# A graph attention layer: maximum turned at tile 18, rows copied at once, edge flags in bf16 cast by the storing DMA

**Profile.** The page is one execution under the profiler, slowest core; times in us unless marked ns, Lnnn a source line. Parts: engine busy times, 40 slices in busy tenths (PEclk is TensorE's granted clock), DMA queues, the critical chain, the costliest instruction groups (busy, mean ns, idle before and its releaser), DMA issues.

```text
span 1803.0 us, 29796 instructions
## 1 busy us (share of the span) xinstructions
PE 1465.1 (81%) x12132; PEld 562.3 (31%) x12272; DVE 1093.1 (61%) x1621; ACT 1186.6 (66%) x1153; POOL 420.1 (23%) x629
## 2 busy tenths in 40 slices
PE   5454674978797979797979797979788999989896
PEld 2111111212121212121212121212122226989896
DVE  7558685667677767866696678757876303222233
ACT  0454774877797969797979797979788994000000
POOL 2223233122313222323141324222331100000000
PEclk8677887998999989898989898989899999999998
DMA  8768595768787977788697959786975452978680
GB/s 202 176 125 184 120 235 98 163 126 203 132 169 133 231 130 158 134 204 157 129 173 184 174 120 195 171 167 124 208 143 124 122 132 39 382 256 279 226 283 19
DMA packets 124305, 303.29 MB, mean 168 GB/s; under 512 B 32561, under 2 KB 32625, under 8 KB 124041
## 3 DMA queue, kind: packets, MB, share of 16 engines
q0 software_dynamic: 64592, 210.93, 57.9%
q1 hardware_dynamic: 57273, 86.24, 15.1%
q10 hardware_dynamic: 2304, 4.20, 0.6%
HBM read 360.89 MB, written 75.56 MB: 242 GB/s over the span
## 4 chain that ended last, share of the span: by engine, by line
PE 33%; issue 28%; DVE 13%; DMA 11%; ACT 10%; POOL 4%; SPq 0%; POOLq 0%; DVEq 0%; ACTq 0%
PE ps L886 16%; DMA off<-rowst 10%; PE ps L889 9%; ACT prob L716 8%; PE ps L876 8%; DVE best L484 4%; POOL off L376 3%; DVE off L474 2%; DVE edge L478 2%; DVE top L522 1%; ACT ps L707 1%; POOL adjb L358 1%; PE ps L847 1%; POOL edges L381 1%; DMA ent<-ent_t 0%
## 5 line engine op out<-in xcount | busy, mean ns | idle before, releaser
L716 ACT ACTIVATE prob<-ps,t_lo 125x1024 f32<-125x1024 f32 x528 | 579.6, 1098 | 256.1 <-PE ps L876 256.1
L707 ACT ACTIVATE ps<-s_bc,t_hi 125x1024 f32<-125x1024 f32 x528 | 590.2, 1118 | 15.8
L886 PE MATMUL ps<-prob,ent 125*64 125x512 f32 x2112 | 589.9, 638 | 7.5 <-ACT denT L725 7.5
L876 PE MATMUL ps<-off,negrow 128*128 128x512 bf16 x916 | 299.6, 398 | 278.9 <-DMA off<-rowst 251.0
L381 POOL DMA_DIRECT2D edges<-edge x264 | 148.7, 563 | 965.8 <-DVE edge L478 947.0
L889 PE MATMUL ps<-prob,ones 125*32 125x256 f32 x4224 | 344.3, 398 | 0.0
L474 DVE TENSOR_SCALAR off<-adjb,code 125x1024 bf16<-125x1024 bf16 x528 | 235.7, 489 | 178.0 <-PE ps L876 177.7
L478 DVE TENSOR_SCALAR edge<-adjb 128x2048 fp8e4<-128x2048 bf16 x264 | 322.2, 1221 | 0.0
L484 DVE TENSOR_TENSOR best<-best,off 125x2048 bf16<-125x2048 bf16 x264 | 321.8, 1219 | 0.0
L938 PE MATMUL ps<-adjb,off 125*128 125x129 f16 x4224 | 247.4, 222 | 10.4 <-issue 5.5
L938 PEld LDWEIGHTS ps<-adjb,off 125*128 125x128 fp8e4 x4224 | 246.0, 99 | 10.8 <-issue 10.7
(11 more groups left out here) (117 smaller groups left out, 447.4 us busy)
## 6 DMA issues: line engine op xcount, KB each, us to landing
adjb<-adj_t POOLq DMA_DIRECT2D x264, 512.0 KB, 8.3
edges<-edge POOLq DMA_DIRECT2D x264, 256.0 KB, 5.6
off<-edges SPq DMA_DIRECT2D x88, 768.0 KB, 5.4
s_bc<-s_row SPq DMA_DIRECT2D x8, 512.0 KB, 8.3
off<-rowst POOLq DMA_DIRECT2D x56, 48.0 KB, 9.8
ent<-ent_t SPq DMA_DIRECT2D x1, 2112.0 KB, 8.9
x_d<-x SPq DMA_DIRECT2D x8, 260.0 KB, 15.8
xs<-x_t SPq DMA_DIRECT2D x8, 256.0 KB, 16.0
```

The lines of the kernel that those rows point to most:

```text
L707: A.activation(score[g % 2][0:J], s_bc[0:J, b % 2, :], ACT.Relu, bias=t_hi[0:J, jt:jt + 1]).then_inc(relu_in, 1)
L716: A.activation(prob[0:J, g % PROBS, :], score[g % 2][0:J], ACT.Exp, bias=t_lo[0:J, jt:jt + 1]).then_inc(prob_in, 1)
L876: ins = M(score[g % 2][:, h * HALF:(h + 1) * HALF], negrow[:, :], off[:, at + h * HALF:at + (h + 1) * HALF], start=False, stop=True, skip_ ...
L886: M(ps[h * F:(h + 1) * F, 4, :], ent[0:J, jt, :], pr[:, h * HALF:(h + 1) * HALF], start=fresh, stop=True, skip_group_check=True)
```

**Old kernel.**

- median of 3 runs: 1805.97 us (1804.43 to 1806.9)
- profiled execution's own time: 1804.86 us
- its span: 1803.0 us, 29796 instructions
- TensorE busy: 1465.1 us (81%)
- VectorE busy: 1093.1 us (61%)
- ScalarE busy: 1186.6 us (66%)
- GpSimd busy: 420.1 us (23%)
- `off` pass of VectorE, 1024 elements (L474): 489 ns
- edge store, issue to landing, median: 5.6 us
- last exponential of layer 0: about 1515 us

**Reference program.**

```python
# layer 0, N = 8192 nodes, 64 features
scores = (x @ W @ a1)[:, None] + (ent @ W @ a2)[None, :]
e = where(scores > 0, scores, 0.2 * scores)
e = where(adj > 0, e, -9e15)
x1 = layernorm(x + elu(softmax(e, axis=1) @ ent + x))
# layer 1
a = (adj == 1); deg = a.sum(axis=1, keepdims=True)
out = layernorm(x1 + concatenate([a @ x1 / deg, x1]) @ weight + bias)
```

**Modification.** The maximum of the next unit is turned at tile 18 of the running one (it was 10 tiles before its end, 22 or 24), its parts at tile 21; in block 0 they are turned 6 and 4 tiles before the end instead of 3 and 1. GpSimd copies the bias rows after the store of the next unit's first pair (it was its fourth) and in pieces of up to 9 pairs (4). VectorE's edge pass writes bf16 into four buffers instead of fp8 into six, and the DMA that stores them casts to fp8. The first three units of block 0 are cut at 6, 13 and 22 pairs. Some small steps of VectorE and ScalarE move by a tile or a few.

```diff
-ESLOTS = 6
-SPREAD = 4
+ESLOTS = 4
+SPREAD = 9
-UNITS = [(0, k0, k1) for k0, k1 in ((0, 5), (5, 12), (12, 21), (21, BP))]
+UNITS = [(0, k0, k1) for k0, k1 in ((0, 6), (6, 13), (13, 22), (22, BP))]
+TURN_BEST, TURN_PARTS, TAKE_ROWS = (6, 18), (4, 21), (3, 21)
+def ahead(u):
+    return 1 <= u <= 3
-        edge = sb("edge", [P, ESLOTS, PW], FP8)
+        edge = sb("edge", [P, ESLOTS, PW], BF16)
 # GpSimd
-                pool.dma_start(edges[q], edge[:, q % ESLOTS, :].bitcast(I16)).then_inc(edge_st[q % ESLOTS], 16)
+                pool.dma_start(edges[q].bitcast(FP8), edge[:, q % ESLOTS, :]).then_inc(edge_st[q % ESLOTS], 16)
-                if b >= 2 and k == 4:
+                if b >= 2 and k == 5:
                     power(b - 2)
-                    if q == first_pair(u + 1) + 3:
+                    if q == first_pair(u + 1) - (u == 0):
                         place_rows(u)
 # VectorE
-                V.tensor_scalar(edge[:, q % ESLOTS, :], a, 1.0, None, ALU.is_equal,
-                                saturate=False).then_inc(edge_in, 1)
+                V.tensor_scalar(edge[:, q % ESLOTS, :], a, 1.0, None, ALU.is_equal).then_inc(edge_in, 1)
+                    if k == 0 and ahead(u - 1):
+                        stats(u - 1)
-                        if k == 3:
+                        if k == 4:
                             add_elu(b - 2)
-                        if k == 5:
+                        if k == 6:
                             split_x1(b - 2)
-                stats(u)
+                close_best(u)          # the first steps of stats(u), now a function
+                if not ahead(u):
+                    stats(u)
 # ScalarE
-                    if u + 1 < U and t == n - (1 if early else 6):
+                    if u + 1 < U and t == (n - TAKE_ROWS[0] if early else TAKE_ROWS[1]):
                         take_rows(u + 1)
-                    if t == 19 and opens(u) and b:
+                    if t == 25 and opens(u) and b:
                         exp_elu(b - 1)
 # TensorE
-                    if u + 1 < U and t == n - (3 if early else 10):
+                    if u + 1 < U and t == (n - TURN_BEST[0] if early else TURN_BEST[1]):
                         turn_best(u + 1)
-                    if u + 1 < U and t == n - (1 if early else 7):
+                    if u + 1 < U and t == (n - TURN_PARTS[0] if early else TURN_PARTS[1]):
                         turn_parts(u + 1)
```

More of the change, by code:

```diff
@@ L499, in _, with close_best @@
             STATS = 8
+            def close_best(u):
+                b = UNITS[u][0]
+                dve.wait_ge(best_up, first_pair(u) + pairs_of(u))
+                V.tensor_tensor(best16[0:J, :], best[0:J, 0:IB], best[0:J, IB:PW], ALU.min).then_inc(best_in, 1)
+                if closes(u) and b + 1 < BLOCKS:
+                    dve.wait_ge(best_in, u + 1)
+                    clear_best(b + 1)
             def stats(u):
@@ L507, in step @@
                     link(ins, stat_step, u * STATS)
[L509 to L513, removed]
                 if u == 0:
```

**After the run.** Faster: a run takes 10.7% less time than it did.

The changed kernel takes 1612.15 us (median of three runs, 1609.99 to 1615.29) against 1805.97 us: a ratio of 0.893, 95% interval 0.8904 to 0.8955. The prediction was 1612 us.

What follows compares the result with a forecast made beforehand. The bound was a wait between units: TensorE, in step with ScalarE, stands for the bias rows. Minus 134 us in later blocks and minus 60 in block 0, layer 1 unchanged: 1806 - 194 = 1612 us, range 1575 to 1690.

Steps and rivals of the forecast that it cites:

- The mechanism: Layer 0: bias rows' chain of about 31 us starts earlier and copies sooner, so TensorE's 14 waits, 162.7 us, go.
- its two terms: Earlier bias rows: minus 134 us in the blocks behind block 0, minus 60 us in block 0.
- The seven later blocks: Layer 0 behind block 0: 14 waits go; 462 tiles at 2.216 us plus about 40, 1064 instead of 1198 us.
- copies go out near tile 22: Later blocks: bias-row copies issued near tile 22, landing about 11 us later, ahead of a 32-tile unit's end.
- Block 0: Same steps move three pairs and three or more tiles at each of four boundaries, about 15 us each: minus 60.
- The two steps as a sum: Per unit: chain started at tile 18, 9 to 13 us sooner; copy after first pair instead of fourth, another 9 us.
- The edge pass: VectorE's bf16 edge pass falls from 1.22 us to about 0.75, with no gain of its own in the sum.
- that only lets VectorE catch up: The shorter edge pass on VectorE, about 0.75 us, was given no amount in the forecast sum.
- longer landings of the bias rows: Under heavier DMA load the rows land later and part of the waits stays; no amount, range leans upward.
- The DMA as the way to the other side: Layer 0: casting store at 6 us a pair lets adjacency loads set the pace, ending near 1880 us; slower 0.07.

**Why the prediction was right, and where its steps were off.**

The mechanism was the forecast one. That the time came within 0.2 us of it is partly luck, as its two terms were off by amounts that cancelled. It priced the earlier bias rows at 60 us in block 0 and 134 us in the seven blocks behind it, and the edge part (bf16 flags in four buffers, and the store that casts them) at nothing. With the new schedule and the old edge pass and store, the traces give 74.3 us in block 0 and 107.9 us behind it; the edge part then took back 12.4 us and gave 19.9 us, so that 61.9 and 127.8 us came out.

**The main cause.** Before, TensorE stood 162.7 us in 14 waits for the bias rows of the next unit (from block 1 on), and ScalarE, which sets the pace of layer 0, stood with it. The change turns the maximum at tile 18 and copies the rows at once, so they land while the unit before still runs. With both steps put back from block 1 on (and the last copy of block 0), the kernel took 1763.6 us instead of 1612.2, and the 14 waits were back at 175.6 us. Over the whole kernel TensorE's waits for these rows fell from 251.0 us to 36.2 us, and ScalarE's idle time ahead of the exponential from 256.1 to 70.3 us; the span fell by 189.5. The row of TensorE's matmul that waits, in the page before:

```profile
L876 PE MATMUL ps<-off,negrow 128*128 128x512 bf16 x916 | 299.6, 398 | 278.9 <-DMA off<-rowst 251.0
```

**The seven later blocks, forecast 134 us less (1064 us left).** From the landing of block 1's rows to the last exponential it was 1186.8 us and is 1059.0 us: 127.8 less. The time left was well sized: 462 tiles at ScalarE's 2.216 us are 1024 us, and 35 us came on top where about 40 were allowed. The time before, 1198 us, was counted to a last exponential at 1515 us that in truth began at 1503.4 us; that is 11 of the 134. The forecast that copies go out near tile 22 held: in one unit they were issued 10.2 us behind the turn at tile 18, 4.6 tiles.

**Block 0, forecast 60 us less.** It gave 61.9 us by the traces, made of the 74.3 and the loss of 12.4 above. With the cuts, turns and copies of block 0 alone put back, but for its last copy, the kernel took 1665.7 us, 53.5 us more, and the later blocks kept their 1058 us. The forecast was about 15 us at each of four boundaries, from the turns and the copies; the new cuts were not in it. The first exponential began only 5.9 us sooner, at 65.0 instead of 70.9 us, so 15 us is an average and not what each gave. What cuts, turns and copies pay one by one in block 0 was not tried.

**The two steps as a sum.** The prediction priced turn and copy as two amounts that add up to the removed wait (9 to 13 us and 9 us a unit). They do not add. Against the changed kernel, copies issued behind the next unit's fourth pair again cost 43 us, turns put back to 10 and 7 tiles before a unit's end 58 us, and both together 151 us. Either alone leaves most of the delay hidden behind the unit still running: with the copy late only 7 units waited for rows, 24.1 us in all, and with the turn late 13 units did, 37.7 us, and much of its cost is a side effect: TensorE stood another 39.6 us for VectorE, which had run out of edge buffers. With both late it was 175.6 us in 14 units. The forecast of the whole did not need the parts one by one.

**The edge pass, forecast 0.75 us and no term of its own.** It fell from 1.221 to 0.685 us. The step "that only lets VectorE catch up", a price of nothing, failed. On the new schedule the edge part pays some 10 us (1612.15 against 1622.66 us without it, ratios to the kernel before 0.893 and 0.8998). In the two traces it loses 12.4 us in block 0 and wins 19.9 us behind it, where TensorE waits less at tile 18 for the maximum. On the old schedule it costs: alone it took 1821.5 us, 1.1% more than before (ratio 1.011, interval 1.0088 to 1.0133). The prediction did name longer landings of the bias rows as a danger, but gave them no amount: on the old schedule the 48 KB copies landed after 14.5 us instead of 9.8 us while they stood on the critical path, and the 14 waits grew from 162.7 to 175.4 us.

The Trainium skill, VectorE: DVE Perf Modes, "The perf-mode tier table", gives a `tensor_scalar` pass over 2048 bf16 elements 693 ns. The trace agrees for the pass with bf16 output: 685 ns. The same pass with fp8 output took 1221 ns.

**The DMA as the way to the other side.** The prediction's rival was that the transfers of a pair, 4.4 us at most by their bytes, might set the pace of layer 0, or 6 us if the cast were dear. The cast was not: where VectorE did wait for its stores, in block 0, the pairs followed each other every 3.71 us, below ScalarE's 4.43 us.

```profile
196.04 0.69 DVE L483 TENSOR_SCALAR edge<-adjb 128x2048 bf16<-128x2048 bf16 x1 [1.01 <-DMA edges<-edge]
...
199.75 0.69 DVE L483 TENSOR_SCALAR edge<-adjb 128x2048 bf16<-128x2048 bf16 x1 [1.02 <-DMA edges<-edge]
```

From 600 to 1200 us the DMA share is 1.02 with the casting store and 0.88 with the plain one, at nearly the same pace of pairs, and the later blocks did not slow down for it. Block 0 did, where VectorE sweeps faster than ScalarE works. The chain of waits of the changed kernel there:

```profile
181.69 18.04 DMA edges<-edge
199.75 0.71 DVE edge L483
...
200.74 14.80 DMA edges<-edge
215.56 0.71 DVE edge L483
...
216.55 13.83 DMA edges<-edge
...
232.26 0.70 DVE best L509
```

VectorE stands for its four edge buffers; the chain holds three stores one behind the other, 46.7 us, before the maximum of block 1's first unit is ready. With the plain store and six buffers block 1 begins 12.4 us sooner. Whether the cast, the doubled bytes read or the two missing buffers do this was not tried apart.

**What to carry to other kernels.**

When an engine at the head of a stage waits for a small result with a long chain behind it (four engines and a DMA here, 31 us), start the chain as early as its data allow and let nothing of lesser urgency stand between its links; then measure the slack, as two delays that each fit into it may not fit together. A cheaper pass on one engine that loads another more heavily is to be priced by what it delays: the same edit cost 20 us while a DMA landing was on the critical path and paid 10 us once it was off it. An engine that issues both urgent and routine transfers in program order holds the routine ones up while it waits for the urgent one's data: with the turn alone late, GpSimd stood 73.6 us for the rows and VectorE 142.0 us for its buffers.

**What the runs showed of the hardware.**

Against the plain store of 256 KB, with the schedule the same, the store that casts 512 KB of bf16 to 256 KB of fp8 raised the DMA share from 600 to 1200 us by 0.14, and the packets of the GpSimd queue from 64,016 to 80,912 for the same 210.93 MB; median landings of the loads beside it went from 9.1 to 14.1 us. The number of edge buffers changed with it, from six to four.

From 600 to 1200 us TensorE's granted clock is 1.00 in the mean in the changed kernel and was 0.93 in the kernel before. Right behind three of the old waits for the rows, in which TensorE had stood idle, it was 0.50 or 0.51 (419 to 423, 497 to 500 and 584 to 587 us): the lower level, 1.2 GHz of 2.4. In the chains of waits of both kernels the four matmuls of a gather take 1.91 us right behind a wait and 1.01 us in steady work. By the Trainium skill, TensorE: Matmul & The Clock Gate, "Part 1", a cold array runs at 1.2 GHz and a warm one at 2.4 GHz; the two durations, near one to two, agree with it.
